# A decay matrix masked by a matrix product, with two groups of operations moved, in a gated delta-rule layer with experts

## The edit

The mask is put into the banks before the exponential: after the product that fills a bank, a second product of the identity with a matrix of -30000 above the mask and 0 elsewhere is added to it, so that the exponential itself gives 0 there. ScalarE writes the exponential straight into the second half of `EM`, and GpSimd computes the first half as the identity less the second half; it no longer makes a product of 2048 columns with two masks. Since ScalarE now writes `EM`, it waits until VectorE has used the `EM` of the chunk before. On ScalarE, the second exponential and the small exp and ln of the gates move ahead of the normalised rows for the experts (`x2n`), which move behind the evictions of the fifth squaring. On VectorE, the sums of the next chunk's norm move ahead of the second router dot product, the gate's two operations ahead of the router's logits, and the rest of the norm (`dve_norm`) from behind the K and QT copies to behind the logits. One constant of the set-up moves to another queue.

```diff
-    c["c_mask"] = np.concatenate([-(i[:, None] < i[None, :]).astype(np.float32),
-                                  (i[:, None] <= i[None, :]).astype(np.float32)], axis=1)
+    c["c_masked"] = np.where(i[:, None] > i[None, :], np.float32(-30000.0), np.float32(0.0))
...
-        mask = take3(2, 128)
+        masked = take(128, BF16)
...
 # TensorE, the same for E 1 with heads 4 to 7
-                    e.matmul(pk[b][:, :], after, dtE[:, 0:4].rearrange("p h i -> p (h i)"),
-                             start=True, stop=True).then_inc(filled[b], 1)
+                    e.matmul(pk[b][:, :], after, dtE[:, 0:4].rearrange("p h i -> p (h i)"), start=True, stop=False)
+                    e.matmul(flat(b), identb, masked[:, None].broadcast_to([128, 4, 128]),
+                             start=False, stop=True).then_inc(filled[b], 1)
...
 # ScalarE
                 if okb:
+                    for hp in range(4 if b_ else 0):
+                        e.wait_ge(*is_out("GA", b_ - 1, hp))
                     b, j = unit["E", b_, 0]
                     e.wait_ge(filled[b], j + 1)
-                    e.activation(dtE[:, 0:4], flat(b), AF.Exp).then_inc(emptied[b], 1)
+                    e.activation(EM[:, 0:4, 1], flat(b), AF.Exp).then_inc(emptied[b], 1)
                 if okd:
                     act_out(e, oT[:, 4:8], flat, "OT", d, 1)
+                if okb:
+                    b, j = unit["E", b_, 1]
+                    e.wait_ge(filled[b], j + 1)
+                    e.activation(EM[:, 4:8, 1], flat(b), AF.Exp).then_inc(emptied[b], 1)
+                if oka:
+                    e.wait_ge(v_z, a + 1)
+                    e.activation(ex[:, a % 2], ex[:, a % 2], AF.Exp, scale=-1.0)
+                    e.drain()
+                    e.activation(lnu[:, a % 2], ex[:, a % 2], AF.Ln, bias=1.0).then_inc(a_ln, 1)
+                if okn:
+                    act_square(e, n, 5)
                 if okr:
                     e.wait_ge(v_nm2, r + 1)
                     if r:
                         e.wait_ge(d_x2n, 16 * r)
                     e.activation(x2n, x2, AF.Identity, scale=st2[:, r % 2], bias=nm2).then_inc(a_x2n, 1)
-                if okb:
-                    b, j = unit["E", b_, 1]
-                    e.wait_ge(filled[b], j + 1)
-                    e.activation(dtE[:, 4:8], flat(b), AF.Exp).then_inc(emptied[b], 1)
-                if oka:
-                    e.wait_ge(v_z, a + 1)
-                    e.activation(ex[:, a % 2], ex[:, a % 2], AF.Exp, scale=-1.0)
-                    e.drain()
-                    e.activation(lnu[:, a % 2], ex[:, a % 2], AF.Ln, bias=1.0).then_inc(a_ln, 1)
-                if okn:
-                    act_square(e, n, 5)
...
 # VectorE
+                if a + 1 < NCH:
+                    dve_norm_sums(v, a + 1)
                 if okr:
                     dve_dot(v, r, 2)
                 if okn:
                     dve_r(v, n, 4)
                 if okr:
                     dve_dot(v, r, 3)
-                    dve_shift2(v, r)
-                    dve_logits(v, r)
                 if oka:
...
                     v.scalar_tensor_tensor(ex[:, a % 2], w, -1.0, w, ALU.mult, ALU.max).then_inc(v_z, 1)
+                if okr:
+                    dve_shift2(v, r)
+                    dve_logits(v, r)
                 if a + 1 < NCH:
-                    dve_norm_sums(v, a + 1)
+                    dve_norm(v, a + 1)
                 if okn:
                     dve_r(v, n, 5)
...
-                if a + 1 < NCH:
-                    dve_norm(v, a + 1)
                 if okd:
                     v.wait_ge(g_xres, d + 1)
...
 # GpSimd
                     e.wait_ge(*is_out("E", b_, 0))
                     e.wait_ge(*is_out("E", b_, 1))
-                    e.tensor_tensor(EM, dtE[:, :, None].broadcast_to([128, H, 2, 128]),
-                                    mask[:, None].broadcast_to([128, H, 2, 128]), ALU.mult).then_inc(g_em, 1)
+
+                    e.tensor_tensor(EM[:, :, 0], identb[:, None].broadcast_to([128, H, 128]), EM[:, :, 1],
+                                    ALU.subtract).then_inc(g_em, 1)
```

More of the change, by code:

```diff
@@ L256, in prog_sync @@
             e.dma_start(up20, dr["c_up20"]).then_inc(d_up, 16)
-            for t, n in ((bias24, "bias24"), (nexpa, "alg"), (upto, "c_upto"), (after, "c_after"), (ones, "c_ones"),
-                         (mask.rearrange("p a i -> p (a i)"), "c_mask"), (br, "brR")):
+            for t, n in ((bias24, "bias24"), (nexpa, "alg"), (upto, "c_upto"), (after, "c_after"), (ones, "c_ones"), (br, "brR")):
                 e.dma_start(t, dr[n]).then_inc(d_c, 16)
@@ L395, in prog_tensor @@
             e.wait_ge(g_set, 1)
-            e.wait_ge(d_id, 32)
+            e.wait_ge(d_id, 48)
             for it in range(-2, NCH + 1):
@@ L413, in prog_tensor @@
                     if b_ == 0:
-                        e.wait_ge(d_c, 16 * 7)
+                        e.wait_ge(d_c, 16 * 6)
                     e.wait_ge(g_dec, b_ + 1)
@@ L470, in prog_tensor @@
                     e.wait_ge(emptied[b], j)
-                    e.matmul(pk[b][:, :], after, dtE[:, 4:8].rearrange("p h i -> p (h i)"),
-                             start=True, stop=True).then_inc(filled[b], 1)
+                    e.matmul(pk[b][:, :], after, dtE[:, 4:8].rearrange("p h i -> p (h i)"), start=True, stop=False)
+                    e.matmul(flat(b), identb, masked[:, None].broadcast_to([128, 4, 128]),
+                             start=False, stop=True).then_inc(filled[b], 1)
                 if oka:
@@ L720, in prog_scalar @@
                     act_square(e, n, 5)
+                if okr:
+                    e.wait_ge(v_nm2, r + 1)
+                    if r:
+                        e.wait_ge(d_x2n, 16 * r)
+                    e.activation(x2n, x2, AF.Identity, scale=st2[:, r % 2], bias=nm2).then_inc(a_x2n, 1)
                 if oka:
@@ L886, in prog_vector @@
                     if a == 0:
-                        v.wait_ge(d_c, 16 * 7)
+                        v.wait_ge(d_c, 16 * 6)
                         v.wait_ge(a_set, 1)
@@ L1076, in prog_gpsimd @@
             e.dma_start(identb, dr["c_ident"]).then_inc(d_id, 16)
+            e.dma_start(masked, dr["c_masked"]).then_inc(d_id, 16)
             e.dma_start(wg, dr["wgbaT"].rearrange("(k p) c -> p k c", p=128)).then_inc(d_id, 16)
```

## What the kernel has to compute

```python
dec = jnp.cumsum(decay, axis=-1)                 # within a chunk
diff = dec[..., :, None] - dec[..., None, :]
L_mask = jnp.exp(jnp.where(lower, diff, -jnp.inf))
M = einsum('bhnid,bhnjd->bhnij', wk_beta, wk) * L_mask
M = jnp.where(strict_lower, M, 0.0)
A = solve_triangular(eye + M, eye, lower=True)
...
attn = einsum('bhid,bhjd->bhij', rk_i, wk_i) * L_i   # then lower triangle
v_new = v_i - wkcd_i @ S
o_i = rk_i * exp(dec_i) @ S + attn @ v_new
S_new = S * exp(dec_i[-1]) + einsum('bhcd,bhce->bhde', wk_i * dw, v_new)
...
x = x + layernorm(x) + o @ W_out.T
logits = layernorm(x) @ Wr + br                  # picks the expert
x = x + expert(layernorm(x))
```

## The kernel as it stood

| | |
|---|---|
| median of 3 runs | 1276.17 us (1267.09 to 1283.84) |
| the profiled execution's own time | 1270.97 us |
| its span (slowest of 8 cores; they take 1235.4 to 1269.4 us) | 1269.4 us |
| busy share of the span: TensorE, VectorE, ScalarE, GpSimd | 82%, 64%, 35%, 43% |
| 100 to 540 us (inside the loop): TensorE, VectorE, ScalarE, GpSimd busy | 344.55, 357.11, 268.38, 311.93 us |
| 700 to 1260 us (experts): TensorE, VectorE, ScalarE, GpSimd busy | 535.15, 316.05, 77.95, 92.86 us |

### Profiler output for the unedited kernel

How to read it: one execution, slowest core, us unless ns; L and a number is a source line. 1 busy time by engine, 2 the same in 40 slices (tenths; PEclk the granted TensorE clock), 3 DMA queues, 4 the chain that set the end, 5 groups by cost and what they waited for, 6 DMA issues and landing times.

```text
span 1269.4 us, 27725 instructions; the slowest of 8 cores (1235.4 to 1269.4 us)
## 1 busy us (share of the span) xinstructions
PE 1043.7 (82%) x7792; PEld 596.5 (47%) x7792; DVE 816.6 (64%) x1929; ACT 447.0 (35%) x893; POOL 544.5 (43%) x481
## 2 busy tenths in 40 slices
PE   2758777777787777774389999899999999989997
PEld 1545555555555555662244344344444445444443
DVE  2787888888888888667324546447364564736556
ACT  2536555656666656563143021020201202021120
POOL 5776766667776677852463011110111110111104
PEclk9879999999999999887699999899899999989999
DMA  9756222122222221515677989869969688995955
GB/s 166 202 71 132 77 76 76 47 71 62 76 76 77 76 69 60 101 51 108 151 204 168 116 102 112 113 84 127 130 86 124 89 125 115 129 134 65 132 108 233
DMA packets 94614, 137.15 MB, mean 108 GB/s; under 512 B 7945, under 2 KB 74313, under 8 KB 94354
## 3 DMA queue, kind: packets, MB, share of 16 engines
q0 software_dynamic: 78064, 94.73, 49.8%
q1 hardware_dynamic: 16418, 40.65, 10.3%
HBM read 181.42 MB, written 26.89 MB: 164 GB/s over the span
## 4 chain that ended last, share of the span: by engine, by line
PE 50%; DVE 16%; DMA 14%; issue 7%; DVEq 5%; ACT 3%; POOL 3%; another core or an unknown queue 1%; ACTq 1%; POOLq 0%
PE bank L596 21%; DMA w<-we 13%; PE bank L623 8%; PE bank L381 6%; DVEq L817 3%; ACT arena L632 3%; PE bank L606 2%; DVE arena L816 2%; POOL w L1059 2%; PE bank L356 2%; DVE arena L758 2%; PE bank L339 2%; PE bank L364 2%; DVE arena L745 2%; PE bank L372 1%
## 5 line engine op out<-in xcount | busy, mean ns | idle before, releaser
L596 PE MATMUL bank<-w,arena 128*128 x1216 | 298.1, 391 | 13.4 <-ACT arena L632 12.2
L623 PE MATMUL bank<-w,arena 128*128 x1216 | 270.2, 379 | 2.1 <-issue 2.1
L948 DVE TENSOR_SCALAR arena<-bank,arena 128x128 bf16<-128x128 bf16 x608 | 130.7, 277 | 219.2 <-PE bank L606 193.3
L738 ACT CAST arena<-bank 128x512 bf16<-128x512 f32 x152 | 89.1, 586 | 484.8 <-PE bank L596 482.8
L958 DVE TENSOR_TENSOR arena<-bank,arena 128x512 f32<-128x512 f32 x304 | 209.8, 692 | 69.3 <-PE bank L623 68.6
L632 ACT CAST arena<-bank 128x512 bf16<-128x512 f32 (+4 forms) x416 | 206.2, 571 | 46.6 <-PE bank L339 43.5
L623 PEld LDWEIGHTS bank<-w,arena 128*128 128x128 bf16 x1216 | 115.7, 98 | 144.3 <-issue 11.7
L596 PEld LDWEIGHTS bank<-w,arena 128*128 128x128 bf16 x1216 | 116.2, 100 | 131.9 <-issue 29.2
L1054 POOL TENSOR_TENSOR arena<-arena 128x1024 bf16<-128x1024 bf16 x80 | 162.4, 2046 | 0.0
L780 DVE TENSOR_TENSOR arena<-bank,arena 128x512 bf16<-128x512 f32 (+1 forms) x192 | 113.6, 607 | 70.3 <-PE bank L356 65.0
L1065 POOL DMA_DIRECT2D w<-we x64 | 47.7, 782 | 216.3 <-PE bank L623 215.0
(11 more groups left out here) (160 smaller groups left out, 1249.3 us busy)
## 6 DMA issues: line engine op xcount, KB each, us to landing
w<-we POOLq DMA_DIRECT2D x128, 512.0 KB, 20.0
arena<-x SPq DMA_DIRECT2D x32, 512.0 KB, 5.8
x_s<-arena SPq DMA_DIRECT2D x16, 512.0 KB, 3.4
xr_s<-arena SPq DMA_DIRECT2D x16, 260.0 KB, 2.1
arena<-xr_s SPq DMA_DIRECT2D x16, 260.0 KB, 2.8
x2n_s<-arena SPq DMA_DIRECT2D x16, 256.0 KB, 2.0
w<-wwT POOLq DMA_DIRECT2D x8, 256.0 KB, 12.6
w<-woT POOLq DMA_DIRECT2D x8, 256.0 KB, 11.6
```

What stands on the lines that cost most here:

```text
L596: m = e.matmul(pk[b][:, :], xsT[:, k, s * 128:(s + 1) * 128], w1[k][:, bass.ds(x, 512)], start=(k == 0), stop=(k == KC - 1))
L623: m = e.matmul(pk[b][:, :], h1T[:, s, f], w2[2 * f + half][:, bass.ds(x, 512)], start=(f == 0 and g > 0), stop=(f == 3))
L738: e.copy(h1[:, s % 2], pk[b]).then_inc(emptied[b], 1)
L948: m = v.tensor_scalar(h1T[:, s, f], pkb[b][:, f * 128:(f + 1) * 128], b1c[:, g % 2, f, s:s + 1], 0.0, ALU.add, ALU.max)
```

## Expected

No engine is saturated in the loop over 16 chunks; each chunk is a round trip through all engines. Delays less what is given back leave 1 us a chunk, 16 us slower: 1290 us, range 1248 to 1318.

## On the chip

Change in run time: +4.0%.

The changed kernel takes 1316.51 us in the median (1309.19 to 1329.83), against 1271.63 us for the kernel before in the same comparison: a ratio of 1.0395, 95% interval 1.0343 to 1.0447. It is slower by 4%, about 45 us; the time lies just under the upper end of the forecast range, and the loss is far larger than the one that was forecast. In some executions the cores of one die run at a lower granted clock and take longer; the ratios and intervals leave such executions out, the medians do not, and of the kernel with VectorE's new order alone, where they were two of four, the other two times are given as well.

A forecast was written before the change was run, and what follows sets the result against it.

The forecast's parts named there:

- Step 1: Chunk loop: GpSimd's products run about 339 to 345 us, the norm moves there, and VectorE stands still as before.
- Step 3: VectorE's sums of the next chunk's norm, moved ahead of the second router dot product: the forecast gave no term.
- Step 2: TensorE in the loop: gram products, second half of the projection and third gram product come 1 to 2 us later.
- Step 4: Per chunk: the earlier exponential and freed GpSimd give something back, leaving 1 us net, 16 us slower in all.
- The other side: Norm runs before GpSimd starts, both stalls vanish: 2 us a chunk, 32 us, 1244 us; faster by over 2%: 0.18.
- The fork: VectorE's norm in the loop: landing in GpSimd's stretch gives 1290 us, slipping in before GpSimd starts gives 1244 us.

## Review

### Why the prediction was wrong

It forecast 1290 us, 1.1% more than the 1276.17 us of before, with a range from 1248 to 1318 us and no change over 2% as the likeliest; measured were 1316.51 us against 1271.63, 4.0% more. The direction was right, and so was the mechanism, that VectorE stands still behind GpSimd with work waiting behind it. The sum was too small by a factor of about three: it took the move of the norm's sums as free, which cost 1.5 us a turn, it sized the delay of the third gram product at 1 to 2 us, which was 2.6, and it put the stalls on the wrong operations.

**What slows the kernel.** VectorE's gate operation and its two logit operations, 3 to 24 columns wide, with data in SBUF, stand still until the GpSimd instruction under way ends: 1.47, 1.78 and 1.73 us where they had taken about 0.2 us each. The change puts them, with the norm, in front of the fifth R addition (the one of the triangular inverse's fifth squaring) and of the copies of K and QT out of PSUM, for which TensorE's gram products wait, and a turn of the loop takes 37.54 us in place of 34.13. This is shown: when GpSimd's subtraction was made to wait until VectorE had finished the norm, and nothing else was altered, the three took 0.18, 0.21 and 0.22 us, the R addition came 4.28 us after the start of the third router dot product instead of 8.68, the third gram product 9.36 us after it instead of 15.60, the turn took 31.57 us, and the kernel 1240.24 us, 0.9782 of the kernel before (0.9687 to 0.9878). The other parts of the change do not cause the loss by themselves: with VectorE's order of before and all the rest of the change the kernel took 1252.38 us, 0.9859 of the kernel before (0.9768 to 0.9950).

Stalls as such are not the loss. In the kernel before, VectorE loses some 3.5 us a turn in the same way, by two operations of the norm and one of the gates of 16 columns each (1.25, 1.59 and 1.28 us in place of about 0.2), against 4.4 us in the changed kernel; but there they stand behind the copies. With VectorE's old order put back and the rest of the change kept, two stalls stand in front of the R addition too, which comes 6.95 us after the start of the third dot product, where it took 3.87 in the kernel before. But the norm behind the copies then runs free, and the third gram product comes after 12.95 us in the mean, against 12.96 in the kernel before and 15.60 in the changed kernel: nothing is lost.

The Trainium skill, page "SBUF — State Buffer", section "Who interferes with whom", says that VectorE and GpSimd share a pair of ports, that a VectorE instruction with two SBUF inputs contends with a GpSimd instruction that reads SBUF, and that whoever comes first keeps the pair for the whole instruction. The trace agrees: a logit operation of three columns, with two SBUF inputs, ends with GpSimd's instruction, after 1.78 us instead of 0.21. The same section says that a VectorE instruction with at most one SBUF input does not contend, outside what it calls the 2-port modes. The trace agrees for the fifth R addition, which adds a PSUM bank to one SBUF tile: it takes 0.612 us in the kernel before, under GpSimd's mask product, and 0.615 us in the changed kernel, with GpSimd idle. Counting inputs is not enough, though: the norm's last operation, which has one SBUF tensor and one factor per partition, was held for 3.68 us when VectorE's new order stood alone in the kernel before; whether it ran in such a mode no run here shows.

**Step 1: the stalls would come as before, and the norm would bear them.** They did come, but ahead of the norm. The forecast had GpSimd start at about 339 us of the turn looked at, 2.2 us after the start of the third dot product, and about 2 us sooner than before. Counted from the end of the addition to the state it was sooner by 1.8 us, as forecast (5.11 us, before 6.90). But VectorE itself was later by 1.5 us (step 3), so that GpSimd started 0.34 us after the third dot product (328.32 to 328.66), before 3.60, and met the gate's and the logit operations, which take until 2.4 us after it when nothing holds them (313.08 to 315.48 with the wait added). By the time the norm ran, at 335 us of the changed kernel's turn, GpSimd had finished, and the norm's operations took 0.15 to 0.37 us. What had filled the time of GpSimd's products in the kernel before, the R addition and the K and QT copies, which read PSUM and so run beside GpSimd, now stood behind the stalls. The addition of the projection's first half came 11.1 us after the third dot product began (328.32 to 339.42), before 12.1 (336.82 to 348.95); counted from the state's addition that is its old moment within 0.5 us, as forecast.

**Step 2: the third gram product 1 to 2 us later.** Counted from the third dot product it came 15.60 us later (328.32 to 343.92), before 12.96 us (336.82 to 349.78): 2.6 us more. Much of this is TensorE's clock. After a stretch in which TensorE had been busy for 3.77 of 8 us, the granted clock was 0.50, its level of 1.2 GHz, from 338 to 341 us; the second half of the projection took 3.37 us there, and 1.89 us at a granted clock of 1.00 where GpSimd waited for the norm. From the first gram product to the third it was 4.33 us (339.59 to 343.92), and 2.48 us there (319.96 to 322.44): about 1.85 us by the clock, which is an estimate from these rows. The lower clock goes with the waits: over the stretch from 100 to 540 us it was 0.95 before, 0.88 after and 0.99 with the wait added. That it follows from them, and is no cause of its own, is read from these three numbers and not shown apart. The rows of the changed kernel, columns as in the stretch with the wait added: busy us of TensorE, weight loads, VectorE, ScalarE and GpSimd, then the granted clock, the DMA share and GB/s.

```profile
100.00:540.00 440.00, 339.20 (x3322) 225.66 (x3320) 334.19 (x691) 242.86 (x519) 252.38 (x196) 0.88 0.23 68
330.00:338.00 8.00, 3.77 (x21) 1.75 (x19) 7.44 (x14) 3.29 (x7) 5.10 (x3) 0.70 0.08 33
338.00:341.00 3.00, 1.80 (x10) 1.10 (x10) 2.56 (x7) 0.57 (x3) 0.00 (x0) 0.50 0.00 0
```

**Step 3: left out.** The sums of the norm, moved ahead of the second dot product, were not in the forecast's sum. They push that product to where GpSimd is busy again: it took 1.95 us, not the 1.21 us of the kernel before, and the third dot product began 4.77 us after the state's addition ended (323.55 to 328.32), before 3.30 us (333.52 to 336.82). That is 1.5 us a turn.

**Step 4: something given back by the earlier exponential and by less work on GpSimd, so that 1 us a turn is left.** It is not seen in this kernel. The 2.6 and 1.5 us of steps 2 and 3 make 4.1; the remaining stretches of the turn are shorter by 0.7, and the turn is 3.4 us longer, not 1. The 0.7 us are no gift of those parts as far as the trace shows: the eight products right behind the third gram product took 2.88 us in the kernel before, after its wait, and 1.89 us in the changed kernel. That something can be had from those parts is shown only with VectorE's old order, where the kernel fell to 0.9859 of before. One wait that is new in the changed kernel, of TensorE for ScalarE's evictions ahead of the projection (23.8 us over 100 to 540 us, before 1.9), is not the loss: it is 28.6 us in that faster kernel too.

**The other side.** The strongest way to a gain was named as the norm slipping in before GpSimd starts, with 2 us a turn and 1244 us. That is what the added wait enforces, with 31.57 us a turn against 34.13 and 1240.24 us. The fork was seen; that the change itself moves VectorE and GpSimd against each other by 3.3 us (step 1), and so decides it the other way, was not.

**Not only this change.** VectorE's new order put alone into the kernel before took 1298.47 and 1299.99 us, about 2.5% more than before, chiefly by one stall: the norm's last operation, 8 columns, came 0.16 us after GpSimd had started on 2048 columns and took 3.68 us. With GpSimd waiting for the norm in that kernel, the same order took 1236.55 us, 0.9811 of before (0.9713 to 0.9908). So the order is no loss by itself. What it costs or gains is decided by who is first.

What was left open: how the 1.4% of the banks and of ScalarE's order with VectorE's old order divide between the two was not tried, nor what the half clock costs apart from the waits.

### What to carry to other kernels

Where VectorE and GpSimd both work on SBUF, give small operations a place by what GpSimd does at that moment: here operations of 3 to 24 columns each cost the rest of a GpSimd instruction. Put PSUM evictions beside GpSimd's long products, and the chain of small operations into its gaps, and enforce the gap with a semaphore: a wait on the engine that is off the critical path can make the kernel faster. When a change lets such an engine start earlier, or the other come later, work out the new distance between the two and list all operations that now meet, not only those that were meant to.

### What was not expected of the hardware

A row of small operations that follow one another with `drain` instructions between them loses against GpSimd's queue time after time: between two GpSimd instructions that follow each other directly, the one waiting operation gets in, and the next waits for the whole of the next instruction (1.47, 1.78 and 1.77 us in a row, at the ends of three GpSimd instructions). And 0.16 us decide over 3.68 us: an operation of eight columns, which takes 0.23 us by itself, stood still for a product of 2048 columns that had just begun.
